# Second attention: the causal mask moves from matmuls on the scores to a GpSimd select on the exponentials, and each weighing comes two units later

### Which function is being tuned?

```python
q = split_heads(x @ w_q)      # 16 heads of 16
k = split_heads(x @ w_k)
v = split_heads(x @ w_v)
scores = jnp.einsum('bhqd,bhkd->bhqk', q, k) * scale
causal = jnp.tril(jnp.ones((s, s), dtype=bool))
scores = jnp.where(causal, scores, -jnp.inf)
probs = jax.nn.softmax(scores, axis=-1)
attn = jnp.einsum('bhqk,bhkd->bhqd', probs, v)
```

### What does the change do?

The scores of a diagonal block get no mask matmul. After each exponential of a diagonal block, GpSimd writes zeros above the diagonal of its first 128 columns, in place. The weighing of a quad is issued two units later than before; on the diagonal it also waits for the quad's four selects. The last weighing comes after the loop.

```diff
         NU, NQ = len(UNITS), len(QUADS)
-        AHEAD = 3
+        DIAGONAL = [n for n, (j, c, h) in enumerate(UNITS) if c == j * P // BANK]
+        AHEAD, WEIGH_LATER = 3, 2
...
+            def cut_diagonals(g):
+
+                for u in DIAGONAL:
+                    pool.wait_ge(b_e, g * NU + u + 1)
+                    tri = pt1[:, (g * NU + u) % PT1_RING, 0:P]
+                    pool.affine_select(out=tri, in_=tri, compare_op=ALU.is_ge, fill=0.0, base=0,
+                                       pattern=[[1, P]], channel_multiplier=-1).then_inc(b_d, 1)
+
...
                                  ).then_inc(s_vg, 1)
+                if g >= 1:
+                    cut_diagonals(g - 1)
+            cut_diagonals(G1 - 1)
...
-                diagonal = q0 == j * P
-                ins = mm(ps[:, n % AHEAD, 0:q1 - q0], ks[:, g * HG + h, j * P:(j + 1) * P],
-                         qs[:, g * HG + h, q0:q1], True, not diagonal)
-                if diagonal:
-                    ins = mm(ps[:, n % AHEAD, 0:P], identb[:], maskt[:], False, True)
-                ins.then_inc(b_s, 1)
+                mm(ps[:, n % AHEAD, 0:q1 - q0], ks[:, g * HG + h, j * P:(j + 1) * P],
+                   qs[:, g * HG + h, q0:q1], True, True).then_inc(b_s, 1)
...
+                if quad * HG in DIAGONAL:
+                    pe.wait_ge(b_d, g * len(DIAGONAL) + DIAGONAL.index(quad * HG) + HG)
                 for h in range(HG):
...
-                    if u % HG == HG - 1:
-                        weigh(g, u // HG)
+                    if n >= HG + WEIGH_LATER - 1 and (n - WEIGH_LATER) % HG == HG - 1:
+                        quad = (n - WEIGH_LATER) // HG
+                        weigh(quad // NQ, quad % NQ)
+            weigh(G1 - 1, NQ - 1)
```

More of the change, by code:

```diff
@@ L315, in two_layers @@
         a_sc, a_min, a_low, a_dma = (sem("a_" + n) for n in ("sc", "min", "low", "dma"))
-        b_s, b_e, b_v, b_o, b_att = (sem("b_" + n) for n in ("s", "e", "v", "o", "att"))
+        b_s, b_e, b_d, b_v, b_o, b_att = (sem("b_" + n) for n in ("s", "e", "d", "v", "o", "att"))
         s_vz, s_vg, s_ones, s_scratch = sem("s_vz"), sem("s_vg"), sem("s_ones"), sem("s_scratch")
```

### Where does the old version spend its time?

The page is one execution under the profiler, slowest core; times in us unless marked ns, Lnnn a source line. Parts: engine busy times, 40 slices in busy tenths (PEclk is TensorE's granted clock), DMA queues, the critical chain, the costliest instruction groups (busy, mean ns, idle before and its releaser), DMA issues.

```text
span 893.5 us, 12782 instructions
## 1 busy us (share of the span) xinstructions
PE 752.3 (84%) x4564; PEld 543.7 (61%) x4564; DVE 608.3 (68%) x1086; ACT 401.5 (45%) x820; POOL 156.0 (17%) x114
## 2 busy tenths in 40 slices
PE   1879899899899898997999689969219886998997
PEld 1768777778678677786877468857103343343334
DVE  6458898588986689885889936564105775686802
ACT  1345454454543454533545433444104323666674
POOL 6012311231312223112221125080100000000000
PEclk9979999999999799998999979979657997999999
DMA  5000000000000100000000042019980000000001
GB/s 191 1 28 1 29 9 1 25 27 0 36 0 1 51 0 0 0 0 1 1 1 1 1 120 70 2 68 113 154 88 1 1 0 2 2 2 2 1 3 48
DMA packets 10148, 24.11 MB, mean 27 GB/s; under 512 B 1208, under 2 KB 3256, under 8 KB 9968
## 3 DMA queue, kind: packets, MB, share of 16 engines
q1 hardware_dynamic: 9632, 21.09, 11.2%
q0 software_dynamic: 464, 2.38, 1.4%
HBM read 21.56 MB, written 4.19 MB: 29 GB/s over the span
## 4 chain that ended last, share of the span: by engine, by line
PE 60%; DVE 18%; DMA 7%; issue 7%; ACT 6%; SPq 2%; DVEq 0%; ACTq 0%
PE ps L1134 52%; PE ps L1248 6%; DVE low L1026 3%; DMA ks<-scratch 3%; DMA scratch<-part_kL 3%; DVE ptl L908 3%; DVE nmin L895 2%; ACT prob L658 2%; DVE w L856 2%; ACT pth L672 2%; DVE hit L847 1%; ACT pt L779 1%; DMA qs<-rows 1%; DVE w0l L883 1%; PE ps L1149 1%
## 5 line engine op out<-in xcount | busy, mean ns | idle before, releaser
L1026 DVE TENSOR_REDUCE low<-ps 128x1 f32<-128x512 f32 (+7 forms) x176 | 93.5, 587 | 61.5 <-PE ps L1134 60.7
L658 ACT ACTIVATE prob<-ps,nmin 128x128 f32<-128x128 f32 (+7 forms) x128 | 94.2, 742 | 89.5 <-DVE nmin L895 88.0
L908 DVE TENSOR_TENSOR ptl<-ps,pth 128x512 fp32r<-128x512 f32 x144 | 98.1, 681 | 38.7 <-ACT pth L672 37.4
L779 ACT ACTIVATE pt<-ps 128x512 f32<-128x512 f32 (+3 forms) x192 | 86.0, 493 | 67.3 <-PE ps L1134 65.9
L672 ACT ACTIVATE pth<-ps 128x512 fp32r<-128x512 f32 x144 | 84.9, 596 | 69.4 <-PE ps L1248 69.4
L856 DVE SCALAR_TENSOR_TENSOR w<-hit,lut_sb,w 128x576 bf16 (+1 forms) x128 | 115.0, 898 | 1.2 <-DVE hit L847 0.5
L895 DVE TENSOR_REDUCE nmin<-ps 128x1 f32<-128x640 f32 (+6 forms) x88 | 90.1, 1024 | 25.4 <-PE ps L1134 20.2
L1248 PE MATMUL ps<-ident,prob 128*128 128x128 f32 x576 | 89.8, 282 | 16.2 <-DVE ptl L908 13.2
L538 POOL CAST oh<-on 128x512 fp32r<-128x512 f32 x32 | 36.9, 1152 | 372.9 <-DVE on L917 372.9
L1134 PE MATMUL ps<-ks,qs 96*128 96x512 bf16 (+3 forms) x192 | 58.4, 336 | 41.4 <-DMA ks<-scratch 34.8
L1248 PEld LDWEIGHTS ps<-ident,prob 128*128 128x128 f32 x576 | 66.8, 144 | 34.4 <-DVE ptl L908 22.3
(11 more groups left out here) (220 smaller groups left out, 1662.8 us busy)
## 6 DMA issues: line engine op xcount, KB each, us to landing
wq_st<-wqkv SPq DMA_DIRECT2D x4, 768.0 KB, 4.3
qs<-scratch SPq DMA_DIRECT2D x6, 512.0 KB, 17.9
ks<-scratch SPq DMA_DIRECT2D x6, 512.0 KB, 17.3
idx_st<-idx SPq DMA_DIRECT2D x4, 576.0 KB, 3.6
wo_st<-wo SPq DMA_DIRECT2D x4, 512.0 KB, 3.3
acc<-x SPq DMA_DIRECT2D x8, 128.0 KB, 2.2
w_st<-w SPq DMA_DIRECT2D x1, 1024.0 KB, 10.9
out<-acc SPq DMA_DIRECT2D x4, 256.0 KB, 2.2
```

The source lines that it names most:

```text
L658: ins = act.activation(prob[:, i % 2, h, 0:causal_width(i)], unit_scores(i, h0)[:, k, :], ACT.Exp, scale=-1.0, bias=nmin[:, i % 2, h:h + 1 ...
L779: act.activation(pt1[:, n % PT1_RING, 0:q1 - q0], ps[:, n % AHEAD, 0:q1 - q0], ACT.Exp, scale=-1.0).then_inc(b_e, 1)
L908: dve.tensor_tensor(ptl[:, b % PT_RING, :], ps[:, T_BANK + m % 2, :], f32(pth[:, b % PT_RING, :]), ALU.subtract).then_inc(tr_l, 1)
L1026: dve.tensor_reduce(dst, ps[:, bank:bank + -(-width // BANK), :].rearrange("p b n -> p (b n)")[:, 0:width], AX_X, ALU.min).then_inc(a_min, 1)
```

### What were the times without the change?

| | |
|---|---|
| measured time | 886.9 us |
| profiled execution | 895.38 us, span 893.5 us |
| TensorE busy | 752.3 us (84%) |
| VectorE busy | 608.3 us (68%) |
| ScalarE busy | 401.5 us (45%) |
| GpSimd busy | 156.0 us (17%) |
| 790 to 810 us: TensorE, VectorE, ScalarE, GpSimd busy | 19.57, 17.92, 12.37, 0.00 us |
| 850 to 893 us: TensorE, VectorE, ScalarE, GpSimd busy | 36.07, 7.95, 26.65, 0.00 us |
| granted clock of TensorE, 790 to 893 us | 1.00 |

### Faster or slower?

Slower: a run takes 0.52% more time than it did.

The kernel after took 893.1 us (median of 20 runs, 890.05 to 899.98) against 889.3 us before in 20 runs beside it (885.47 to 894.63). The ratio is 1.0052, with an interval of 1.0033 to 1.0071: slower by 0.5%, where 883.5 us had been forecast. A run over 1.5% above the fastest of its kernel is left out of the ratios.

What follows compares the result with a forecast made beforehand. TensorE and VectorE were taken to bound the second attention's first three head groups in turns, ScalarE the last. Masks' 3.9 us less 0.5 us for the last select gave 3.4 us off 886.9: 883.5 us, range 879.5 to 888.5.

Steps and rivals of the forecast that it cites:

- the masks give back 3.9 us: Second attention, TensorE: 128 mask matmuls free 7.7 us; 0.9 us counts in each of three groups, 1.2 in the last.
- the selects take about 0.3 us and do not slow VectorE's minima: GpSimd, nearly idle: 128 selects added, 294 ns for one of 128x128, about 1.2 us for four; minima 684 ns per chunk.
- they cost 0.5 us, at the last weighing: End of the kernel: only the last weighing has no room and waits for the last select, about 0.5 us with signals.
- the weighing comes two units later ... so it should seldom wait: TensorE's diagonal weighings: two units of 0.75 us give 1.5 us, against about 1.2 us for four selects; no cost counted.
- The strongest way to the other side: Selects two or three times as long, or slowing VectorE's minima, hold TensorE: about 892 us; slower by over 0.5% given 0.13.

### Why was the prediction wrong?

**The main cause is the delay of the weighing, which the forecast took to be free.** The weighing is the product of the exponentials with the values; the change issues it two units (one unit is one exponential) later on TensorE. With selects and no masks, but each weighing right after its quad's last exponential (a quad is four units), the kernel took 885.1 us, 0.9938 of the one before (0.9895 to 0.9980); with the weighing two units later it took 893.1 us, 1.0052 of it (1.0033 to 1.0071). From VectorE's first copy of the low rows (the minima that go beneath the queries, one copy for each of the four groups of heads) to the end of the kernel these are 149.70 and 157.45 us, and 152.55 us before, each in one profiled execution. The sum by these totals:

| step | us |
|---|---|
| masks left out (152.55 to 148.80) | -3.75 |
| selects, weighing at its old place (to 149.70) | +0.90 |
| weighing two units later (to 157.45) | +7.75 |
| together | +4.90 |

- **TensorE's clock, 4.0 of the 7.75 us.** In each of the first three groups TensorE waits for the DMAs that bring the next group's low rows. Before, the weighing of the eleventh of the group's 12 quads, 1.06 us long, stood ahead of that wait in TensorE's order. Two units later it stands behind the first scores that need the DMAs, and TensorE is busy for only 0.87 of the 3 us that end just behind the wait, where it was busy for 2.11 before. Then its granted clock fell from 1.00 (2.4 GHz) to 0.50 (1.2 GHz) for over 3 us, behind all three waits, and again behind all three when the selects were taken out and the delay kept. Six matmuls whose results are overwritten, put into the wait, kept the clock at 1.00 and took the total from 157.45 to 153.46 us, though they are added work. The Trainium skill, in "TensorE: Matmul & The Clock Gate", Part 1: The HAM clock gate (the "warmup" mystery), says that the throttled state is the default and that activity releases it; the section "HAM oscillation — how this bites in real kernels" tells of waits for DMA that bring the low clock back at each turn of a loop. The trace of the kernel after agrees: the clock fell to 0.50 behind each of its three DMA waits.
- **ScalarE's copy of the output, 2.4 of the 7.75 us.** ScalarE copies the second half of a group's output behind the third exponential of the next group. The group's last weighing is now issued only just ahead of that, so ScalarE stands at the copy: 8.5 us idle ahead of the eight copies after, 1.3 us before. With the wait filled, putting the copy two units later took the total from 153.46 to 150.72 us, and 0.3 us of this lay in the first stretch, ahead of any moved copy.
- **The rest, 1.35 us**, stays open. From VectorE's second copy of the low rows to the end, the kernel with the wait filled and ScalarE's copy later still took 1.70 us more than the one without the delay (116.30 against 114.60 us), and ScalarE still stood 0.74 us at each of two copies of the output. From the first copy of the low rows to the second, ahead of all these waits and copies, the delay gains 0.35 us (34.75 against 35.10).

Point by point:

- That the masks give back 3.9 us, half of their 7.7 us of TensorE time: right in size, 3.75 us with the masks alone left out; from copy to copy and to the end it was 1.03, 0.87, 0.87 and 0.98 us, where 0.9 for each of three groups and 1.2 for the last had been forecast. The reasons given for halving the 7.7 us were not tested by themselves.
- That the selects take about 0.3 us and do not slow VectorE's minima: right, 292 ns, and the minima stayed at 684 ns. That they cost 0.5 us, at the last weighing: not so in the kernel that was forecast. With the delay in place taking the selects out changed the total by 0.01 us, and ScalarE stood 1.65 us at its last copy with and without them; only without the delay did they cost 0.9 us. The Trainium skill, in "GPSIMD Engine Reference", section 8. Key points, names contention on the shared interfaces for VectorE instructions in a 2-port mode or with two SBUF inputs; the minima read PSUM, and the trace shows none.
- That "the weighing comes two units later ... so it should seldom wait": this is the step that failed. It asked only whether the selects would be done in time. It did not ask what the weighing had been doing at its old place, that is, filling the DMA wait, nor who waits for its result at a fixed point, that is, ScalarE's copy. The two units stood in the sum at nothing and cost 7.75 us; all that they could save was the 0.9 us that the selects cost without them.
- The strongest way to the other side was given as slow selects, with 892 us. The time came near that, 893.1 us, by another way: with the selects taken out and the delay kept, the total was 157.44 us against 157.45.

Whether the masks themselves help to hold the clock is not shown. With the masks kept and only the delay made, the clock fell behind one of three waits instead of all three, and the kernel took 895.6 us, 1.0070 of the one before (1.0039 to 1.0100); but TensorE's idle stretches around the wait where it fell (0.55 and 1.36 us) and the next, where it did not (0.55 and 1.34 us), are nearly the same. With the masks alone left out it fell behind none.

### What carries over to other kernels?

Before moving work later on an engine that works in order, look at what it fills where it stands and who waits for its result at a fixed place. Here a wait for a DMA in which TensorE stood idle for 1.45 us cost 1.3 us more through the halved clock behind it, three times. Change such a delay by itself: here the masks replaced by selects gained 2.9 us, and the slack given to them as a precaution lost 7.75. Where the parts ahead of the change vary from run to run, compare traces from a landmark inside the stage.

### What did the runs show that had not been expected?

- No idle stretch of TensorE around the wait was longer than 1.45 us, and still its clock fell to 0.50 behind it; with the delay but the masks kept it stayed at 1.00 behind a wait with an idle stretch of 1.34 us.
- The part ahead of the first copy of the low rows, the same in all kernels, ended between 731.4 and 741.0 us in the eight profiled executions, a spread of nearly 10 us. Intervals of whole-kernel ratios were 0.4% to 0.85% wide, while the stretches from the second copy to the third and from the third to the fourth agreed within 0.03 us in the same execution wherever the clock behaved alike.
- Two kernels that differ in 128 selects on GpSimd and their waits ran this stage within 0.01 us of each other.
